# Two graph layers on eight cores: centring moved into the weight and the residual, and the order of loads changed

### Which function is being tuned?

```python
x, adj = _rec_inputs()                      # 4096x128, 4096x4096, fp32
...
a = adj + jnp.eye(n, dtype=adj.dtype)       # layer 0
d = jax.lax.rsqrt(jnp.sum(a, axis=1))
adj_norm = d[:, None] * a * d[None, :]
support = input @ weight
out = adj_norm @ support + bias
...
msg = z @ W + B                             # layer 1; MU = 1, SIGMA = 0.5, CUTOFF = 1
sens = sensitivity(dist_matrix, MU, SIGMA)  # exp(-(1/r - 1/mu)**2 / (2 sigma**2))
weights = jnp.where(dist_matrix < CUTOFF, sens, 0.0)
return weights @ msg
...
h = jnp.maximum(_layernorm(x, axis=-1), 0.0)
x = x + _L0_gnn_ref(h, adj, L0_gnn_weight, L0_gnn_bias)
h = jnp.maximum(_layernorm(x, axis=-1), 0.0)
x = x + _L1_gnn_ref(h, adj, L1_gnn_W, L1_gnn_B)
return x
```

### What does the change do?

The 129th column of weight 0 holds the row mean of the weight, and the other 128 are centred on VectorE, so that `support` comes out centred, with its mean in column 128. The residual is centred on VectorE too. So the banks of slabs 0 to 6 hold centred values, and ScalarE reads ReLU and square from them directly: the copy (`mix_out`) and the centring product (`centre1`) of these slabs are gone. The own slab, whose uncentred values the end needs, carries columns 1 to 128, that is 127 centred features and the mean; two products with small matrices give back its centred and its plain values. The bias moves from GpSimd to VectorE. The stages of the last part lag by 1, 2 and 3 slabs instead of 2, 3 and 5, and the residual is made one slab ahead instead of two. Of some columns the first cells are loaded inside the row that comes before them (`HEADS`), and the tables and constants of the plan are others; the rest of the diff is the plan's search for slots, semaphores and the two small matrices.

```diff
+TRIO = 3
+TRIO_BANKS = 5
+TRIOS = (TILES + TRIO - 1) // TRIO
...
-AGAIN = {11: 2, 12: 1, 13: 9, STEPS: STEPS, STEPS + 1: STEPS}
-OWN_LOAD = [7, 7, 9, 10, 10, 11, 11, 13]
-EDGE_TILES = {8: 2, 9: 6, 10: 2, 11: 2, 12: 4, 13: 4, 14: 2, 17: 4, 18: 4, 19: 2}
+AGAIN = {12: 6, 13: 6, STEPS: STEPS, STEPS + 1: STEPS}
+OWN_LOAD = [7, 8, 9, 10, 11, 11, 12, 13]
+EDGE_TILES = {8: 4, 10: 6, 11: 4, 12: 4, 14: 2, 15: 2, 16: 2, 18: 4, 19: 4}
 EDGES_FROM = min(EDGE_TILES)
-DEGREE_AT = [2, 3, 4, 5, 6, 4, 3, 3, 4, 5, 2, 4, 4, 4]
+DEGREE_AT = [4, 5, 5, 4, 6, 3, 6, 5, 5, 2, 4, 4, 4, 5]
 OWN_AT = 0
 OWN_LATE = 0
+HEADS = [(2, 0), (4, 2), (4, 1), (2, 4), (1, 0), (3, 0), (2, 0), (4, 3), (2, 3), (3, 0), (1, 2), (2, 1), (2, 0), (4, 0)]
...
+ROW0_FROM = 3
+SPREAD_LAG, PROJECT_LAG, LAYER1_LAG, DIAG_AT, RESIDUAL_LEAD = 1, 2, 3, 9, 1
+ACC_EARLY = (5, 6, 7, 8, 9, 10, 11, 12, 13,)
...
-            loads += groups("row", s + 1, s, PAIRS) + groups("column", s, s + 2, STEPS)
+            row, (at, count) = groups("row", s + 1, s, PAIRS), HEADS[s]
+            head = min(s + 2 + count, STEPS)
+            loads += row[:at] + groups("column", s, s + 2, head) + row[at:] + groups("column", s, head, STEPS)
...
-        support = sb("support", [P, TILES, D])
+        support = sb("support", [P, TILES, D + 1])
...
-        weight = [sb(f"weight{n}", [D, D]) for n in range(2)]
+        weight = [sb("weight0", [D, D + 1]), sb("weight1", [D, D])]
+        token_sum, token_mean = sb("token_sum", [P, SLAB_T]), sb("token_mean", [P, SLAB_T])
...
-        mixed = [col_sum[:, (4 + n) * SLAB:(5 + n) * SLAB] for n in range(2)]
+        residual_own = col_sum[:, 4 * SLAB:4 * SLAB + SLAB_T * (D + 1)].rearrange("p (t f) -> p t f", f=D + 1)
...
-        result, x1_own = mixed
+        result, x1_own = own_acc[:, :], spare[:, SLAB:2 * SLAB]
...
+        def trio_out(k):
+
+            at = k % TRIO * (D + 1)
+            return bank[2 + k // TRIO % TRIO_BANKS][:, at:at + D + 1]
...
-                if j >= OTHER:
-                    pe.wait_ge(support_raw, j - OTHER + 1)
-                pe.matmul(bank[j % OTHER][:, :], centre[:, :], xt[j], start=True, stop=True).then_inc(centred, 1)
+                if j >= 2:
+                    pe.wait_ge(squared0, j - 1)
+                pe.matmul(bank[j % 2][:, :], centre[:, :], xt[j], start=True, stop=True).then_inc(centred, 1)
...
-                    last = pe.matmul(bank[j % OTHER][:, tile_cols(t)], relu[j % 2][:, tile_cols(t)], weight[0][:, :],
-                                     start=True, stop=True)
-                last.then_inc(projected, 1)
+                    k = j * SLAB_T + t
+                    if k % TRIO == 0 and k // TRIO >= TRIO_BANKS:
+                        pe.wait_ge(support_raw, k // TRIO - TRIO_BANKS + 1)
+                    pe.matmul(trio_out(k), relu[j % 2][:, tile_cols(t)], weight[0][:, :], start=True, stop=True)\
+                      .then_inc(projected, 1)
...
-                        last = pe.matmul(bank[OTHER][:, :], support[:, k, :], own[:, k, :], start=k == pieces[0] * PIECE_K,
+                        last = pe.matmul(bank[OTHER][:, :], support[:, k, 1:D + 1], own[:, k, :], start=k == pieces[0] * PIECE_K,
...
+                    rest = xb[j % XB][:, t, :] if j < OTHER else residual_own[:, t, 1:D + 1]
+                    last = pe.matmul(bank[j][:, tile_cols(t)], rest, ident[:, :], start=False, stop=True,
...
-            def centre1(j):
-                pe.wait_ge(mixed_out, j + 1)
-                pe.matmul(bank[j][:, :], centre[:, :], mixed_own if j == OTHER else mixed[j % 2],
-                          start=True, stop=True).then_inc(centred1, 1)
+            def turn_own():
+
+                pe.wait_ge(made, 16)
+                pe.wait_ge(mixed_out, 1)
+                pe.matmul(bank[OTHER][:, :], from_rest_centred[:, :], mixed_own, start=True, stop=True).then_inc(centred1, 1)
...
-            LAGS = ((finish, 0), (centre1, 1), (spread_out, 2), (project1, 3), (layer1, 5))
+            LAGS = ((finish, 0), (spread_out, SPREAD_LAG), (project1, PROJECT_LAG), (layer1, LAYER1_LAG))
             for n in range(SLABS + LAGS[-1][1]):
+                if n == SLABS:
+                    turn_own()
...
-                    if stage == layer1 and n == SLABS + 1:
+                    if stage == layer1 and n == DIAG_AT:
 
                         pe.wait_ge(diag_ready, 1)
-                        pe.wait_ge(message_ready, 2)
+                        pe.wait_ge(message_ready, 3)
                         pe.matmul(bank[1][:, :], ones[:, :], diag, start=True, stop=True).then_inc(dbc_ready, 1)
+                        pe.matmul(bank[2][:, :], from_rest[:, :], mixed_own, start=True, stop=True).then_inc(x1_turned, 1)
...
-            def mix_out(j):
+            def norm_parts(j):
                 act.wait_ge(slab_done, j + 1)
-                if 2 <= j < OTHER:
-                    act.wait_ge(centred1, j - 1)
-                act.activation(mixed_own if j == OTHER else mixed[j % 2], bank[j][:, :], ACT.Copy).then_inc(mixed_out, 1)
-
-            def norm_parts(j):
-                act.wait_ge(centred1, j + 1)
+                if j == OTHER:
+                    act.activation(mixed_own, bank[j][:, :], ACT.Copy).then_inc(mixed_out, 1)
+                    act.wait_ge(centred1, 1)
...
-            LAGS = ((mix_out, 0), (norm_parts, 1), (norm_seed, 2))
+            LAGS = ((norm_parts, 0), (norm_seed, SPREAD_LAG))
...
-            pool.wait_ge(consts_in, 3 * 16)
-            for j in range(SLABS):
-                pool.wait_ge(xb_in[j % XB], 16 * (j // XB + 1))
-                pool.tensor_tensor(xb[j % XB], xb[j % XB], bias[0][:, :].unsqueeze(1).to_broadcast([P, SLAB_T, D]), ALU.add)\
-                    .then_inc(xb_ready, 1)
...
             def residual(j):
 
-                dve.wait_ge(xb_ready, j + 1)
+                tokens = xb[j % XB]
+                if j == 0:
+                    dve.wait_ge(consts_in, 3 * 16)
+                dve.wait_ge(xb_in[j % XB], 16 * (j // XB + 1))
+                for t in range(SLAB_T):
+                    last = dve.scalar_tensor_tensor(tokens[:, t, :], tokens[:, t, :], 1.0, bias[0][:, :], ALU.mult, ALU.add,
+                                                    accum_out=token_sum[:, t:t + 1])
+                last.then_inc(biased, 1)
+                dve.wait_ge(biased, j + 1)
+                dve.tensor_scalar(token_mean[:, :], token_sum[:, :], 1.0 / D, None, ALU.mult).then_inc(mean_ready, 1)
+                dve.wait_ge(mean_ready, j + 1)
                 for t in range(SLAB_T):
                     k = j * SLAB_T + t
-                    last = dve.scalar_tensor_tensor(xb[j % XB][:, t, :], xb[j % XB][:, t, :], droot[:, k:k + 1], support[:, k, :],
-                                                    ALU.mult, ALU.add)
-                last.then_inc(residual_ready, 1)
+                    last = dve.tensor_scalar(tokens[:, t, :], tokens[:, t, :], token_mean[:, t:t + 1], droot[:, k:k + 1],
+                                             ALU.subtract, ALU.mult)
+                if j == OTHER:
+                    last = dve.tensor_tensor(residual_own[:, :, D], token_mean[:, :], droot[:, slab_tiles(j)], ALU.mult)
+                last.then_inc(residual_scaled, 1)
+                dve.wait_ge(residual_scaled, j + 1)
+                if j == OTHER:
+                    dve.tensor_tensor(residual_own[:, :, D], residual_own[:, :, D], support[:, slab_tiles(j), D], ALU.add)
+                dve.tensor_tensor(residual_own[:, :, 0:D] if j == OTHER else tokens, tokens, support[:, slab_tiles(j), 0:D], ALU.add)\
+                   .then_inc(residual_ready, 1)
...
+            dve.wait_ge(weight_in, 16)
+            dve.tensor_reduce(token_sum[:, 0:1], weight[0][:, 0:D], AX.X, ALU.add).then_inc(weight_row_sum, 1)
+            dve.wait_ge(weight_row_sum, 1)
+            dve.tensor_scalar(weight[0][:, D:D + 1], token_sum[:, 0:1], 1.0 / D, None, ALU.mult).then_inc(weight_mean, 1)
+            dve.wait_ge(weight_mean, 1)
+            dve.tensor_scalar(weight[0][:, 0:D], weight[0][:, 0:D], weight[0][:, D:D + 1], None, ALU.subtract)\
+               .then_inc(weight_ready, 1)
+
+            for n in range(TRIOS):
+                first, end = n * TRIO, min((n + 1) * TRIO, TILES)
+                dve.wait_ge(projected, end)
+                dve.tensor_copy(support[:, first:end, :], bank[2 + n % TRIO_BANKS][:, 0:(end - first) * (D + 1)]
+                                .rearrange("p (t f) -> p t f", f=D + 1)).then_inc(support_raw, 1)
+                if ROW0_FROM <= n < ROW0_FROM + len(rows[0]):
+                    sum_row(rows[0][n - ROW0_FROM], 0)
+            for load in rows[0][max(TRIOS - ROW0_FROM, 0):]:
+                sum_row(load, 0)
...
-            LAGS = ((residual, -2), (var_out, 2), (refine_rstd, 2), (give_message, 3))
-            for n in range(-2, SLABS + 4):
```

(97 more changed lines are left out.)

13 lines of the change are left out of this document (6 added, 7 removed).

### What did one profiled run look like?

How to read it: one execution, slowest core, us unless ns; L and a number is a source line. 1 busy time by engine, 2 the same in 40 slices (tenths; PEclk the granted TensorE clock), 3 DMA queues, 4 the chain that set the end, 5 groups by cost and what they waited for, 6 DMA issues and landing times.

```text
span 363.3 us, 4676 instructions; the slowest of 8 cores (356.7 to 363.3 us)
## 1 busy us (share of the span) xinstructions
PE 325.8 (90%) x1136; PEld 194.0 (53%) x1136; DVE 237.1 (65%) x375; ACT 157.1 (43%) x359; POOL 13.6 (4%) x20
## 2 busy tenths in 40 slices
PE   5993892969699799999999979999998999999996
PEld 2883531534265366646556447567554676655642
DVE  0398948778788887559998379895333685644430
ACT  3244210303021312303070976393879959899200
POOL 1000000000000000000000000000050222000000
PEclk9998796998989989999999988999999999999999
DMA  7999999999999999999992989816994111000000
GB/s 174 331 344 345 328 342 336 346 335 340 336 334 343 320 316 333 296 312 322 292 247 69 268 274 289 268 61 204 287 350 172 60 58 29 2 1 1 2 0 29
DMA packets 23081, 82.61 MB, mean 227 GB/s; under 512 B 2448, under 2 KB 2960, under 8 KB 17936
## 3 DMA queue, kind: packets, MB, share of 16 engines
q1 hardware_dynamic: 22048, 81.27, 69.7%
q10 hardware_dynamic: 1008, 1.05, 1.0%
HBM read 82.05 MB, written 0.26 MB: 227 GB/s over the span
## 4 chain that ended last, share of the span: by engine, by line
PE 53%; DMA 29%; DVE 8%; issue 4%; ACT 2%; SPq 2%; DVEq 0%; ACTq 0%
DMA store<-adj_cells 28%; PE bank L502 18%; PE bank L507 11%; PE bank L576 8%; DVE row_part L768 3%; PE bank L521 3%; PE bank L567 2%; PE bank L553 2%; PE bank L547 2%; PE bank L559 2%; PE bank L441 2%; SPq L419 2%; PE bank L453 1%; DVE own_sum L846 1%; DVE col_sum L814 1%
## 5 line engine op out<-in xcount | busy, mean ns | idle before, releaser
L502 PE MATMUL bank<-store,support 128*128 128x512 f32 x308 | 145.3, 614 | 14.0 <-DMA store<-adj_cells 11.1
L502 PEld LDWEIGHTS bank<-store,support 128*128 128x128 f32 x308 | 59.3, 197 | 77.2 <-issue 76.1
L507 PE MATMUL bank<-store,support 128*128 128x256 f32 x280 | 72.0, 407 | 8.7 <-ACT support L639 5.1
L507 PEld LDWEIGHTS bank<-store,support 128*128 128x128 f32 x280 | 56.6, 205 | 26.4 <-issue 19.1
L613 ACT ACTIVATE degree<-bank 128x2 f32<-128x2 f32 (+1 forms) x15 | 2.6, 172 | 135.8 <-PE bank L484 134.1
L768 DVE TENSOR_TENSOR row_part<-row_part,store 128x1024 f32<-128x1024 f32 x37 | 45.3, 1224 | 15.4 <-DMA store<-adj_cells 12.7
L830 DVE TENSOR_TENSOR store<-store 128x1024 f32<-128x1024 f32 x16 | 19.3, 1223 | 17.5 <-ACT store L655 17.3
L521 PE MATMUL bank<-store,support 128*128 128x512 f32 x64 | 28.5, 593 | 1.5 <-ACT support L639 1.5
L576 PE MATMUL bank<-store 128*128 128x512 f32 x64 | 28.5, 592 | 0.0
L846 DVE TENSOR_TENSOR own_sum<-own_sum,store 128x512 f32<-128x512 f32 x30 | 20.7, 691 | 6.3 <-DMA store<-adj_own 3.6
L817 DVE TENSOR_TENSOR col_sum<-col_sum,store 128x256 f32<-128x256 f32 (+3 forms) x32 | 22.7, 709 | 3.3
(11 more groups left out here) (80 smaller groups left out, 292.6 us busy)
## 6 DMA issues: line engine op xcount, KB each, us to landing
store<-adj_cells SPq DMA_DIRECT2D x33, 1024.0 KB, 28.1
store<-adj_cells SPq DMA_DIRECT2D x59, 256.0 KB, 12.4
store<-adj_cells SPq DMA_DIRECT2D x23, 512.0 KB, 12.3
store<-adj_own SPq DMA_DIRECT2D x8, 1024.0 KB, 7.5
store<-adj_cells SPq DMA_DIRECT2D x9, 768.0 KB, 22.0
store<-x_turned SPq DMA_DIRECT2D x8, 256.0 KB, 6.2
store<-x_tiles SPq DMA_DIRECT2D x5, 256.0 KB, 2.5
store<-x_tiles ACTq DMA_DIRECT2D x3, 256.0 KB, 10.3
```

The lines of the kernel that those rows point to most:

```text
L502: last = pe.matmul(bank[j][:, :].rearrange("p (h w) -> p h w", w=W), support[:, k, :], cut, start=first, stop=False, skip_group_check=True)
L507: last = pe.matmul(bank[j][:, half], support[:, k, :], store[:, slot, a, :], start=first and n == 0, stop=False, skip_group_check=True)
```

### What were the times without the change?

| what | value |
|---|---|
| time, median of 3 runs | 364.92 us (363.42 to 366.16) |
| profiled execution: time, span of the slowest core | 364.87 us, 363.3 us |
| TensorE busy | 325.8 us, 90% of the span |
| VectorE busy | 237.1 us, 65% |
| ScalarE busy | 157.1 us, 43% |
| HBM read | 82.05 MB |
| TensorE busy from 45 to 100 us, DMA share there | 40.63 of 55 us, 1.00 |
| TensorE busy from 100 to 250 us, DMA share there | 142.87 of 150 us, 0.86 |
| VectorE busy from 285 to 320 us, from 320 to 345 us | 20.71 of 35 us, 10.44 of 25 us |
| chain that ended last | TensorE 53%, DMA 29%, VectorE 8% |

### Faster or slower?

New time over old: 1.0146, so slower.

The changed kernel took 370.9 us (median of 4 runs, 369.5 to 371.6) against 364.85 us: a ratio of 1.0146 with an interval of 1.011 to 1.0181. It is slower by 6.05 us. The profiled execution has a span of 369.3 us against 363.3 us.

The account below looks back on a forecast made before the run. TensorE's work bounds the last part, waits for cells the part before. Saving 6.3 us less three waits of 1.5 us gains 1.8 us; with 2.6 us of cell waits, 364.9 - 1.8 - 2.6 = 360.5 us, range 354.5 to 366 us.

Parts of the forecast that it names:

- the centring products of 7.3 us go: Last part, TensorE: centring products of slabs 0 to 6 go, one of about 1.0 us is added; -6.3 us.
- the first residual comes 1.5 us late: Last part's start: VectorE's first three-pass residual ends near 282.6 us, where TensorE wants it at 281.1 us; +1.5 us.
- the own slab's turn waits 1.5 us: End of last part: own slab's ReLU and square stand between its centring product and TensorE's next sums; +1.5 us.
- VectorE is late for one or two more slabs, 1.5 us: Last part: with 2 us more for each slab, VectorE is late for one or two next slabs, beside the masks; +1.5 us.
- the term of 1.5 us: Last part: the forecast wait for VectorE being late with one or two of the next slabs, beside the masks; +1.5 us.
- a fifth of the 14.6 us of waits for cells goes, 2.6 us: Before the last part: column cells inside rows give TensorE products sooner, holding up degrees a little; -2.6 us.
- The way to the other side that the prediction named: VectorE, with 16 us more, sets the last part's pace and held-up rows delay degrees: about 370 us; slower by over 1% 0.10.
- Its second half, rows held up by column cells: Before the last part: rows held up by column cells delay the degrees; part of the about 370 us case, no own size.
- The short lags, which were expected to cost at the end: End of last part: less other work between the own slab's centring product and TensorE's next sums, within a +1.5 us wait.

### Why was the prediction wrong?

The prediction said 360.5 us and faster; 370.9 us were measured. The main cause is VectorE's residual in three passes (bias with row sums, centring and scaling, addition of `support`). Put alone into the kernel before, it raised the time from 366.2 to 375.0 us (ratio 1.026, 1.023 to 1.029); taken out of the changed kernel alone, with four operations a slab instead, which leave out the bias and the centring, it left 365.3 us of 370.9 us.

- That the centring products of 7.3 us go, with one product added, and that 6.3 us of TensorE's work in the last part are saved: the work went, but less of it, and most of the time did not follow. With the products gone and the residual kept small, in the old order and with the old lags, TensorE was at work for 84.6 us of the last part against 89.7 us before, at a granted clock of 1.00 in both: 5.1 us are saved. The term was too large as busy times of overlapping products were added up: in the kernel before, a centring product of two instructions counts 1.04 us so, and the next product starts 0.86 us after it (286.17 and 287.03 us). The last part of that run was 88.7 us against 91.2 us, as 2.1 us of waits for ScalarE's ReLU and square and 0.5 us for `var` came in place of the rest.
- That the first residual comes 1.5 us late: TensorE waited 1.8 us for it. Its working (own products end at 277.7 us, two operations of 0.69 us, 3.1 us for the residual) adds up to 282.2 us and not to the 282.6 us it gave, so to 1.1 us late. That the own slab's turn waits 1.5 us: it waited 1.38 us on the slowest core. Both waits came as forecast, and near in size.
- That VectorE is late for one or two more slabs, 1.5 us: this step failed. It asked only when the residual is ready for TensorE. But VectorE makes the variance of a slab behind a later slab's residual and the masks, ScalarE has the logarithm of that variance ahead of its edge groups, and the ReLU and square of a later slab stand behind these. So ScalarE idled 8.6 us for `var` between 285 and 345 us (3.9 us with the small residual), then ran the edge groups late and almost without a gap, and TensorE waited 1.3 us for ReLU and square and 2.0 us for messages: 3.3 us. The Trainium skill says in "TensorE: Matmul & The Clock Gate" (the table at its head) that the queues of ScalarE and VectorE are strict FIFO. By that rule a ready edge group can't pass a logarithm that waits, and the trace agrees: the first of two masks of 1.22 us each, from 315.53 us on, was done at 316.75 us, and its group started at 318.49 us, behind the logarithm.
- What was left out of the sum altogether is that an idle TensorE can also lose its clock. TensorE's named waits in the last part are 7.8 us in the changed kernel and 1.5 us before, so it was at work for 95.9 - 7.8 = 88.1 us and 91.2 - 1.5 = 89.7 us: 1.6 us less, where 5.1 us less work was to be done. The 3.5 us between are the lower clock, as far as groups of the same work show it (3.3 us): layer 1 products 31.2 us against 28.5 us, projections 9.6 us against 9.0 us. Behind the wait of 1.34 us at 337 us eight layer 1 products took 6.02 us, which took 3.60 us elsewhere, and the stretch from 330 to 345 us had a granted clock of 0.83; before, it was 1.00. With this clock the term of 1.5 us measures 6.8 us.
- The same two parts are seen where nothing but the residual, with its bias, was changed in the kernel before: the last part grew from 91.2 to 101.1 us on the slowest core, 5.6 us of it by waits and 4.3 us by the same products at a lower clock (0.50 from 320 to 326 us).
- That a fifth of the 14.6 us of waits for cells goes, 2.6 us (a fifth is 2.9 us): the waits went, to 10.2 us, but not the time. The waits for what VectorE makes for the degrees grew by as much: for `own_acc` from 2.6 to 4.6 us, for `row_sum` from 1.8 to 3.0 us, for `var` at the start from 1.2 to 2.6 us (sums of the waits on the slowest core of each). The last part began at 270.3 us on the slowest core, 268.9 us before. With the old order put back into the changed kernel it began at 269.8 us and the time was 369.2 us. So this step failed too: in place of a gain of 2.6 us stands a loss of 1.4 us on the slowest core. The diff also makes `support` leave the banks three tiles at a time at the start, with row sums in between; no run took that back by itself.
- The way to the other side that the prediction named, VectorE setting the pace at about 370 us, came near in number, and was given one chance in ten. VectorE did set the pace, but by its order and not by its load: it was busy for 59% of 285 to 320 us before and for 83% after, so by the busy share the added work, 18.6 us in all, still had room. Its second half, rows held up by column cells, is at most the 1.4 us above.
- The short lags, which were expected to cost at the end, gain beside this residual: with the lags of before in the changed kernel the ratio to the kernel before was 1.023 (1.021 to 1.026), with the short ones 1.015.

What stays open: no run left the three passes in place and moved the variance ahead of them in VectorE's order, so that the order costs the time, and not the amount of work as such, is read from the timelines and not shown by a run. Why the clock fell behind some idle times and not behind others is not shown, and a residual made ahead of the last part wasn't tried.

### What carries over to other kernels?

Work moved to an engine with idle time can be paid for by everything behind it in that engine's order. Before adding up busy shares, list what each engine has to do between two items that another engine waits for, and follow the delay through the engines in turn: here from VectorE (the variance of slab 3) to ScalarE to TensorE (the ReLU and square of slab 6). A stage where TensorE never waits can be worth more than its waits: behind one stall of 1.34 us eight products took 2.4 us longer than elsewhere, while stalls of 1.78 and 1.38 us on the same core cost only themselves. Seven centring products taken out of a full engine saved 5.1 us of its work and gave back 2.5 us, since the next wait was close behind; add up starts, not busy times, when products overlap.

### What did the runs show that was not expected?

- Four VectorE operations on 128x128 take 1.11 us, one on 128x512 takes 0.69 us, for the same elements (the operations differ: subtract and scale, and an addition). The Trainium skill says in "VectorE: DVE Perf Modes" (the TRN2 errata) that many small tiles pay a fixed cost each. The rows agree.
- The cores 0 and 1, 2 and 3, 4 and 5, 6 and 7 part further in the changed kernel. Span and mean granted clock of each core:

```profile
core 0: 367.1 us, clock 0.949
core 1: 359.4 us, clock 0.957
core 2: 361.1 us, clock 0.952
core 3: 367.2 us, clock 0.958
core 4: 369.3 us, clock 0.945
core 5: 360.6 us, clock 0.953
core 6: 368.9 us, clock 0.939
core 7: 361.0 us, clock 0.951
```
In this execution one core of each two ends 6.1 to 8.7 us behind the other (0.7 to 5.0 us in the profiled one before); with the same order of loads it is 6.6 to 10.1 us where the old lags were put back, and 5.7 to 10.6 us where the residual was kept small. With the old order it is 0.8 to 6.2 us in the changed kernel, and 0.0 to 8.6 us with the folding and a small residual. A single execution says little here, as pairs of the kernel before differ by up to 9.2 us in others; but over all executions of each kernel the mean difference is 6.6 to 7.4 us in the three kernels with the new order and 4.0 to 4.7 us in the five with the old one, the kernel before among them. The mean start of the last part over the cores is 264.9 us after and 266.3 us before, while that of the slowest core is later: in this execution the new order brought one core of each two forward, and the slowest sets the time. The Trainium skill says in "HBM Reference" (Specifications) that two cores share the bandwidth of an HBM domain. The runs fit that, but none of them separates the cores, so the cause is not shown.
